# Stores issued by ScalarE on a queue of their own, loads left to SyncE

## The chip, the cores and the metric

The kernel runs on one core of one Trainium2 chip. The metric is the device time of one execution in microseconds (us), smaller being better. The profiled execution has a span, from its first to its last instruction, and a time of its own that lies a little above the span.

## The reference

The input x has 32 images of 112 x 112 pixels and 96 channels, all float32. Each image is group-normalized in 32 groups of three channels; a depthwise 5 x 5 convolution gives a gate, and the gate, the normalized value and x are put together:

```python
def _gn(v, G=32, eps=1e-5):
    g = v.reshape(B_, H_, W_, G, C_ // G)
    m = jnp.mean(g, axis=(1, 2, 4), keepdims=True)
    s = jnp.var(g, axis=(1, 2, 4), keepdims=True)
    return ((g - m) / jnp.sqrt(s + eps)).reshape(v.shape)

# conv: depthwise, 5 x 5, SAME, of n = _gn(x)
gate = conv(n) * alpha + bias
out = x + gate * n + n
```

## The kernel before

The work is cut into 64 units. A unit is one group (three channels) of 16 images; it lies in SBUF as 128 partitions x 12 jobs x 16 images x 28 patches. A job is a strip of the image for one channel, and two jobs make a pair, so a unit has six pairs. A unit's x comes in three chunks of four jobs (two pairs) each: 128 partitions x 1792 float32, 7168 bytes in a partition, 917,504 bytes in all. Each chunk is loaded by one DMA, changed in place, and stored by one DMA. So a unit moves three loads and three stores, and every second unit the taps of a new group (128 x 504 float32, 258,048 bytes).

The tile `x` has five slots, a unit in each. Unit u lies in slot u % 5, so the loads of unit u + 4 go into the slot that unit u - 1 has left, and each of its chunks waits until the same chunk of u - 1 is stored (`x_stored[slot][c]`).

The engines do this for a unit u:

- VectorE (DVE) takes statistics of 16 images by `bn_stats` (L228), three units ahead: in the loop over u it runs those of u + 3 between the six gates of u. The first of them waits for all three chunks of u + 3. A gate (L284) computes t = (conv + bias + 1) * g of a pair from PSUM. Between them stand the short operations that turn moments into scale and shift for u + 2.
- TensorE (PE) averages the moments (L347) and makes the convolution of a pair with 32 matmuls (L380).
- ScalarE (ACT) normalizes: 16 ACTIVATEs (L199) write g of unit u + 1 in the loop over u. The first waits for the scale and shift of u + 1 and for the last gate of u - 1, whose g slot it overwrites; PE waits for the last of the 16 (`g_ready`). Then comes the square root for u + 2 (L192), and for even u the scaling of the next group's taps (L186, three ACTIVATEs).
- GpSimd (POOL) adds t to x in place, one operation a pair (L464), and counts `pair_added`.
- SyncE (SP) issues all DMAs, on one queue. In its loop over u it issues, in this order: the store of chunk 1 of u - 1, the load of chunk 0 of u + 4, the store of chunk 2 of u - 1, the load of chunk 1 of u + 4, in odd units the taps, the store of chunk 0 of u, the load of chunk 2 of u + 4. A store (L130) waits for the two pairs of its chunk to be added, a load (L123) for the store that frees its place. What waits at the head of this queue holds all that stands behind it.

Of the kernel before, what the change touches and what calls it, by code (L numbers as in the profile page):

```python
# [25 lines left out]
UNIT_IMAGES = 16  # L26
UNITS_PER_GROUP = IMAGES // UNIT_IMAGES
UNITS = GROUPS * UNITS_PER_GROUP
JOBS = STRIPS * GROUP_CH
JOB = UNIT_IMAGES * PATCHES  # L30
PAIRS = JOBS // 2
CHUNKS = 3
CHUNK_JOBS = JOBS // CHUNKS
CHUNK_PAIRS = CHUNK_JOBS // 2
RUN = 512 // UNIT_IMAGES

X_SLOTS = 5
G_SLOTS = 2
# [12 lines left out]
def build(nc, x_in, taps_in, masks_in, alpha_in, bias_in, matrices_in, out):  # L51
# [5 lines left out]
    with ExitStack() as ctx:  # L57
        def sb(name, shape):
            return ctx.enter_context(nc.sbuf_tensor(name, shape, fp32))

        def sem(name):
            return ctx.enter_context(nc.semaphore(name))

        x = sb("x", [P, X_SLOTS, JOBS, UNIT_IMAGES, PATCHES])
# [29 lines left out]
        x_stored = [[sem(f"x_stored{s}_{c}") for c in range(CHUNKS)] for s in range(X_SLOTS)]  # L94
# [10 lines left out]
        coefficients_ready = sem("coefficients_ready")  # L105
        dve_step = sem("dve_step")
        g_ready = sem("g_ready")
# [3 lines left out]
        pair_gated = sem("pair_gated")  # L111
        pair_added = sem("pair_added")
# [3 lines left out]
        @block.sync  # L116
        def _(sp):
            def load(u, c):
                slot, visit = u % X_SLOTS, u // X_SLOTS
                if visit:  # L120
                    sp.wait_ge(x_stored[slot][c], visit * 16)
                jobs = slice(c * CHUNK_JOBS, (c + 1) * CHUNK_JOBS)
                sp.dma_start(x[:, slot, jobs].rearrange("p n b j -> p (n b j)"),  # L123
                             x_in[u, :, c, :]).then_inc(x_loaded[slot][c], 16)

            def store(u, c):
                slot = u % X_SLOTS
                sp.wait_ge(pair_added, u * PAIRS + (c + 1) * CHUNK_PAIRS)
                jobs = slice(c * CHUNK_JOBS, (c + 1) * CHUNK_JOBS)
                sp.dma_start(out[u, :, c, :],  # L130
                             x[:, slot, jobs].rearrange("p n b j -> p (n b j)")
                             ).then_inc(x_stored[slot][c], 16)

            def load_taps(group):
                if group >= W_SLOTS:
                    sp.wait_ge(weights_ready, group - W_SLOTS + 1)
                sp.dma_start(taps[:, group % W_SLOTS].rearrange("p c e m -> p (c e m)"),
                             taps_in[group]).then_inc(taps_loaded[group % W_SLOTS], 16)

            load(0, 0)  # L140
            sp.dma_start(matrices[:], matrices_in).then_inc(constants_loaded, 16)
            sp.dma_start(masks[:], masks_in).then_inc(constants_loaded, 16)
            sp.dma_start(alpha[:], alpha_in.to_broadcast([P, 1])).then_inc(constants_loaded, 16)
            sp.dma_start(bias[:], bias_in.to_broadcast([P, 1])).then_inc(constants_loaded, 16)
            load(0, 1)
            load(0, 2)
            load_taps(0)
            for u in range(1, X_SLOTS):
                for c in range(CHUNKS):
                    load(u, c)  # L150
                if u == 1:
                    load_taps(1)
            for u in range(UNITS):
                ahead = u + X_SLOTS - 1
                more = u >= 1 and ahead < UNITS
                if u >= 1:
                    store(u - 1, 1)
                if more:
                    load(ahead, 0)
                if u >= 1:  # L160
                    store(u - 1, 2)
                if more:
                    load(ahead, 1)
                if u % 2 == 1 and u // 2 + 2 < GROUPS:
                    load_taps(u // 2 + 2)
                store(u, 0)
                if more:
                    load(ahead, 2)
            store(UNITS - 1, 1)
            store(UNITS - 1, 2)  # L170
            for slot in range(X_SLOTS):
                visits = (UNITS - slot + X_SLOTS - 1) // X_SLOTS
                for c in range(CHUNKS):
                    sp.wait_ge(x_stored[slot][c], visits * 16)

        @block.scalar
        def _(act):
            def scale_taps(group):

                slot = group % W_SLOTS  # L180
                act.wait_ge(taps_loaded[slot], (group // W_SLOTS + 1) * 16)
                if group >= W_SLOTS:
                    act.wait_ge(pair_convolved, (group - W_SLOTS + 1) * UNITS_PER_GROUP * PAIRS)
                for variant in range(VARIANTS):
                    blocks = weights[:, slot, variant, :, FIRST:].rearrange("p c (e k) -> p c e k", k=HALF)
                    last = nc.scalar.activation(blocks[:, :, :, 0:MAIN], taps[:, slot], ACT.Copy,  # L186
                                                scale=tap_scale[:, variant:variant + 1])
                last.then_inc(weights_ready, 1)

            def root(u):  # L190
                act.wait_ge(var_ready, u + 1)
                nc.scalar.activation(std[:], var_ps, ACT.Sqrt, bias=eps[:, 0:1]).then_inc(std_ready, 1)  # L192

            def normalize(u):
                act.wait_ge(coefficients_ready, u + 1)
                if u >= G_SLOTS:
                    act.wait_ge(pair_gated, (u - G_SLOTS + 1) * PAIRS)
                for b in range(UNIT_IMAGES):
                    last = nc.scalar.activation(  # L199
                        g[:, u % G_SLOTS, :, b, 1:1 + PATCHES], x[:, u % X_SLOTS, :, b, :], ACT.Identity,  # L200
                        scale=rstd[:, u % 2, b:b + 1], bias=shift[:, u % 2, b:b + 1])
                last.then_inc(g_ready, 1)

            act.wait_ge(scales_ready, 1)
            act.wait_ge(cleared, 3)
            scale_taps(0)
            root(0)
            normalize(0)
            root(1)
            for u in range(UNITS):  # L210
                if u + 1 < UNITS:
                    normalize(u + 1)
                if u + 2 < UNITS:
                    root(u + 2)
                if u % 2 == 0 and u // 2 + 1 < GROUPS:
                    scale_taps(u // 2 + 1)

        @block.vector
        def _(dve):
# [365 lines left out]
```

## Time and profile before

| | before |
|---|---|
| runs, median (lowest to highest) | 1005.0 us (1001.43 to 1012.38) |
| profiled execution, own time | 1005.59 us |
| its span | 1003.8 us |
| granted TensorE clock, mean share | 0.997 |
| PE busy | 944.1 us, 94% |
| DVE busy | 932.1 us, 93% |
| POOL busy | 803.8 us, 80% |
| ACT busy | 659.8 us, 66% |
| moved by DMA | 362.73 MB, mean 361 GB/s |

Busy times are shares of the span. The matmuls are pipelined and their ends are modelled, so PE's figure is no measure of its peak. Issuing a DMA and waiting on a semaphore do not count as busy.

### The profile page before, as it was taken

Reading aid. Unit: us, or ns where it says so; the run is one execution under the profiler, and the core shown is the slowest. Engines: PE = TensorE matmul, PEld = TensorE weight load, DVE = VectorE, ACT = ScalarE, POOL = GpSimd, SP = SyncE. Lnnn points to the kernel's source line nnn. Section 1 sums busy time; section 2 is a strip of 40 time slices with the busy share of each in tenths; the row PEclk is TensorE's granted clock in tenths of the full one; section 3 lists DMA queues with packets and bytes.
Section 4 is the critical chain, followed back from the end, with each engine's and each line's share of the span. In section 5 each row is a group of like instructions: output and inputs, shape, how many; then the busy total and the mean of one; then the engine's idle time right before and its main releaser. Section 6 shows DMA issues by size and latency. Waiting matters only on the chain.

```text
span 1003.8 us, 32329 instructions
## 1 busy us (share of the span) xinstructions
PE 944.1 (94%) x13824; PEld 613.9 (61%) x13824; DVE 932.1 (93%) x1989; ACT 659.8 (66%) x1186; POOL 803.8 (80%) x388
## 2 busy tenths in 40 slices
PE   0799999999999999999999999999999999999996
PEld 0466565666656655665665666565566666666675
DVE  5899989999999999999999999999999999999963
ACT  2666766766866766775665866766866766776770
POOL 0288888888888888887888888888888888888887
PEclk9999999999999999999999999999999999999998
DMA  9699999999999999999999999999999999999754
GB/s 352 257 339 369 356 357 375 391 394 372 385 382 382 374 375 371 382 379 378 367 354 376 374 386 388 369 368 378 368 382 384 378 392 380 384 377 380 294 206 199
DMA packets 60623, 362.73 MB, mean 361 GB/s; under 512 B 7104, under 2 KB 11328, under 8 KB 60480
## 3 DMA queue, kind: packets, MB, share of 16 engines
q1 hardware_dynamic: 60480, 360.67, 94.1%
q8 instruction: 108, 1.77, 0.7%
q14 instruction: 35, 0.29, 0.1%
HBM read 184.49 MB, written 176.16 MB: 359 GB/s over the span
## 4 chain that ended last, share of the span: by engine, by line
DVE 54%; DMA 27%; issue 7%; POOL 6%; PE 4%; SPq 0%; POOLq 0%; DVEq 0%; ACT 0%
DVE moments L228 26%; DVE t L284 23%; DMA x<-x_in 15%; DMA out<-x 12%; POOL x L464 6%; PE conv L380 4%; DVE moments L247 1%; DVE scratch L261 1%; DVE scratch L266 1%; DVE rstd L271 1%; DVE rstd_raw L257 1%; DVE scratch L239 1%; DVE offset L239 0%; PE averages L347 0%; DVE square_sum L252 0%
## 5 line engine op out<-in xcount | busy, mean ns | idle before, releaser
L464 POOL TENSOR_TENSOR x<-x,t 128x896 f32<-128x896 f32 x384 | 803.6, 2100 | 195.5 <-DVE t L284 194.9
L380 PE MATMUL conv<-g,weights 64*64 64x448 f32 (+1 forms) x12288 | 938.7, 450 | 15.4 <-DVE t L284 12.4
L380 PEld LDWEIGHTS conv<-g,weights 64*64 64x64 f32 x12288 | 581.1, 133 | 316.0 <-issue 191.0
L199 ACT ACTIVATE g<-x,shift,rstd 128x336 f32<-128x336 f32 x1024 | 581.5, 663 | 221.1 <-DVE t L284 218.7
L228 DVE BATCH_NORM_STATS2 moments<-x 128x6 f32<-128x336 f32 x1024 | 453.3, 496 | 24.2 <-DMA x<-x_in 23.1
L284 DVE SCALAR_TENSOR_TENSOR t<-conv,bias_plus_one,g 128x896 f32<-128x896 f32 x384 | 436.7, 1137 | 18.2 <-PE conv L380 17.9
L347 PEld LDWEIGHTS averages<-moments,matrices 64*64 64x64 f32 x1024 | 49.9, 136 | 39.0 <-issue 19.1
L192 ACT ACTIVATE std<-averages,eps 128x16 f32<-128x16 f32 x64 | 17.5, 273 | 85.1 <-PE averages L347 85.1
L347 PE MATMUL averages<-moments,matrices 64*64 64x16 f32 x1024 | 46.1, 204 | 27.4 <-DVE moments L228 27.3
L186 ACT ACTIVATE weights<-taps,tap_scale 128x504 f32<-128x504 f32 x96 | 61.4, 704 | 0.0
L347 PEld LDWEIGHTS averages<-square_sum,matrices 64*64 64x64 f32 x512 | 31.7, 134 | 26.9 <-DVE square_sum L252 22.6
L347 PE MATMUL averages<-square_sum,matrices 64*64 64x16 f32 x512 | 34.5, 201 | 9.4 <-DVE square_sum L252 9.2
L257 DVE RECIPROCAL rstd_raw<-std 128x16 f32<-128x16 f32 x64 | 15.1, 236 | 2.5 <-ACT std L192 2.5
L252 DVE TENSOR_REDUCE square_sum<-moments 128x16 f32<-128x64 f32 x64 | 14.1, 220 | 2.2
L239 DVE TENSOR_TENSOR scratch<-moments,averages 128x32 f32<-128x32 f32 x64 | 12.5, 196 | 2.9 <-PE averages L347 2.9
L247 DVE SCALAR_TENSOR_TENSOR moments<-scratch,offset 128x32 f32<-128x32 f32 x64 | 13.0, 204 | 2.2
L266 DVE SCALAR_TENSOR_TENSOR scratch<-scratch,rstd_raw 128x16 f32<-128x16 f32 x64 | 11.7, 182 | 2.2
L261 DVE SCALAR_TENSOR_TENSOR scratch<-averages,rstd_raw 128x16 f32<-128x16 f32 x64 | 11.7, 182 | 2.2
L271 DVE SCALAR_TENSOR_TENSOR rstd<-scratch,rstd_raw 128x16 f32<-128x16 f32 x64 | 11.1, 174 | 2.2
L276 DVE SCALAR_TENSOR_TENSOR shift<-averages,rstd 128x16 f32<-128x16 f32 x64 | 11.1, 174 | 2.2
L239 DVE TENSOR_TENSOR offset<-moments,averages 128x32 f32<-128x32 f32 x64 | 12.0, 188 | 0.0
L186 ACT ACT_TABLE_LOAD x1 | 1.3, 1283 | 13.0 <-DMA taps<-taps_in 13.0
(10 smaller groups left out, 5.9 us busy)
## 6 DMA issues: line engine op xcount, KB each, us to landing
x<-x_in SPq DMA_DIRECT2D x192, 896.0 KB, 7.7
out<-x SPq DMA_DIRECT2D x192, 896.0 KB, 7.2
taps<-taps_in SPq DMA_DIRECT2D x32, 252.0 KB, 8.0
matrices<-matrices_in SPq DMA_DIRECT2D x1, 64.0 KB, 4.2
masks<-masks_in SPq DMA_DIRECT2D x1, 1.5 KB, 4.0
alpha<-alpha_in SPq DMA_DIRECT2D x1, 0.5 KB, 4.1
bias<-bias_in SPq DMA_DIRECT2D x1, 0.5 KB, 5.4
```

The source lines that it names most:

```text
L186: last = nc.scalar.activation(blocks[:, :, :, 0:MAIN], taps[:, slot], ACT.Copy, scale=tap_scale[:, variant:variant + 1])
L199: last = nc.scalar.activation(g[:, u % G_SLOTS, :, b, 1:1 + PATCHES], x[:, u % X_SLOTS, :, b, :], ACT.Identity, scale=rstd[:, u % 2, b:b + ...
L228: last = nc.vector.bn_stats(moments[:, u % 2, b].rearrange("p e n -> p (e n)"), x[:, slot, :, b, :])
L239: last = nc.vector.tensor_tensor(into, moments[:, u % 2, :, :, 1], mean_ps.unsqueeze(2).to_broadcast([P, UNIT_IMAGES, 2]), ALU.subtract)
L247: nc.vector.scalar_tensor_tensor(moments[:, u % 2, :, :, 0], offset_ps, float(BN_COUNT), offset[:], ALU.mult, ALU.mult).then_inc(dve_step, 1)
L257: nc.vector.reciprocal(rstd_raw[:], std[:]).then_inc(dve_step, 1)
L261: nc.vector.scalar_tensor_tensor(newton_a, var_ps, EPS, rstd_raw[:], ALU.add, ALU.mult).then_inc(dve_step, 1)
L266: nc.vector.scalar_tensor_tensor(newton_b, newton_a, -0.5, rstd_raw[:], ALU.mult, ALU.mult).then_inc(dve_step, 1)
L284: nc.vector.scalar_tensor_tensor(t[:, pair % T_SLOTS], conv[pair % PSUM_PAIRS][:, :, :, 0:PATCHES].rearrange("p n b j -> p (n b) j"), bias ...
L347: return nc.tensor.matmul(columns[into * HALF:(into + 1) * HALF], matrices[inputs, matrix, :], values[inputs], start=start, stop=stop)
L380: return nc.tensor.matmul(conv[pair % PSUM_PAIRS][into * HALF:(into + 1) * HALF, j, :, first:last], weights[inputs, u // UNITS_PER_GROUP % ...
L464: nc.gpsimd.tensor_tensor(xp, xp, tp, ALU.add).then_inc(pair_added, 1)
```

## The change

The three stores of a unit leave SP's program and go into ACT's, so they are issued from ACT's own hardware queue. ACT's 16 normalizes are cut into runs of 4, 9 and 3. After the first four it issues the store of chunk 2 of u - 1, after nine more the store of chunk 0 of u, and at the end of the loop's body, behind the square root and the scaling of taps, the store of chunk 1 of u. Each store waits for the same `pair_added` as before. SP keeps the loads and the taps: for each u from 1 on the three loads of u + 4, then in odd units the taps. The waits of the loads are the same.

```diff
-            for u in range(UNITS):
+            for u in range(1, UNITS):
                 ahead = u + X_SLOTS - 1
-                more = u >= 1 and ahead < UNITS
-                if u >= 1:
-                    store(u - 1, 1)
-                if more:
-                    load(ahead, 0)
-                if u >= 1:
-                    store(u - 1, 2)
-                if more:
-                    load(ahead, 1)
+                if ahead < UNITS:
+                    for c in range(CHUNKS):
+                        load(ahead, c)
                 if u % 2 == 1 and u // 2 + 2 < GROUPS:
                     load_taps(u // 2 + 2)
-                store(u, 0)
-                if more:
-                    load(ahead, 2)
-            store(UNITS - 1, 1)
-            store(UNITS - 1, 2)
...
+            def store(u, c):
+                slot = u % X_SLOTS
+                act.wait_ge(pair_added, u * PAIRS + (c + 1) * CHUNK_PAIRS)
+                jobs = slice(c * CHUNK_JOBS, (c + 1) * CHUNK_JOBS)
+                act.dma_start(out[u, :, c, :],
+                             x[:, slot, jobs].rearrange("p n b j -> p (n b j)")
+                             ).then_inc(x_stored[slot][c], 16)
...
             for u in range(UNITS):
                 if u + 1 < UNITS:
-                    normalize(u + 1)
+                    normalize(u + 1, range(0, 4))
+                if u >= 1:
+                    store(u - 1, 2)
+                if u + 1 < UNITS:
+                    normalize(u + 1, range(4, 13))
+                store(u, 0)
+                if u + 1 < UNITS:
+                    normalize(u + 1, range(13, 16))
                 if u + 2 < UNITS:
                     root(u + 2)
                 if u % 2 == 0 and u // 2 + 1 < GROUPS:
                     scale_taps(u // 2 + 1)
+                store(u, 1)
+            store(UNITS - 1, 2)
```

On ACT, one even unit of the loop before the change (L199 are the normalizes, L192 the square root, L186 the scaling of taps, in brackets what each waits for):

```order
L199 ACTIVATE g<-x,shift,rstd 128x12x28 [waits pair_gated,coefficients_ready]
L199 ACTIVATE g<-x,shift,rstd 128x12x28 x15
L192 ACTIVATE std<-averages,eps 128x16 [waits var_ready]
L186 ACTIVATE weights<-taps,tap_scale 128x3x3x56 [waits pair_convolved,taps_loaded0]
L186 ACTIVATE weights<-taps,tap_scale 128x3x3x56 x2
```

The same place after it (L189 are now the normalizes, L173 the square root, L167 the scaling, L179 the stores, which stand between them):

```order
L189 ACTIVATE g<-x,shift,rstd 128x12x28 [waits pair_gated,coefficients_ready]
L189 ACTIVATE g<-x,shift,rstd 128x12x28 x3
L179 DMA out<-x 128x1792 [waits pair_added]
L189 ACTIVATE g<-x,shift,rstd 128x12x28 x9
L179 DMA out<-x 128x1792 [waits pair_added]
L189 ACTIVATE g<-x,shift,rstd 128x12x28 x3
L173 ACTIVATE std<-averages,eps 128x16 [waits var_ready]
L167 ACTIVATE weights<-taps,tap_scale 128x3x3x56 [waits pair_convolved,taps_loaded0]
L167 ACTIVATE weights<-taps,tap_scale 128x3x3x56 x2
L179 DMA out<-x 128x1792 [waits pair_added]
```

The order of the ACTIVATEs among themselves is the same; two stores stand ahead of the last normalize, and so ahead of `g_ready`.

On SP, one unit before the change; the digits of a semaphore's name are slot and chunk:

```order
L130 DMA out<-x 128x1792 [waits pair_added]
L123 DMA x<-x_in 128x1792 [waits x_stored2_0]
L130 DMA out<-x 128x1792 [waits pair_added]
L123 DMA x<-x_in 128x1792 [waits x_stored2_1]
L137 DMA taps<-taps_in 128x504 [waits weights_ready]
L130 DMA out<-x 128x1792 [waits pair_added]
L123 DMA x<-x_in 128x1792 [waits x_stored2_2]
```

The same unit after it (L129 are the taps):

```order
L123 DMA x<-x_in 128x1792 [waits x_stored2_0]
L123 DMA x<-x_in 128x1792 [waits x_stored2_1]
L123 DMA x<-x_in 128x1792 [waits x_stored2_2]
L129 DMA taps<-taps_in 128x504 [waits weights_ready]
```

No load stands behind a store any more, and the taps stand behind all three loads of their unit instead of behind two.

## Rows read from the trace of the kernel before

**Rows 1.** The page: busy us; queue: packets, MB, share; group: busy, mean ns | idle.

```profile
PE 944.1 (94%) x13824; PEld 613.9 (61%) x13824; DVE 932.1 (93%) x1989; ACT 659.8 (66%) x1186; POOL 803.8 (80%) x388
...
q1 hardware_dynamic: 60480, 360.67, 94.1%
...
L199 ACT ACTIVATE g<-x,shift,rstd 128x336 f32<-128x336 f32 x1024 | 581.5, 663 | 221.1 <-DVE t L284 218.7
```

**Rows 2.** The page, the chain that ended last, by engine.

```profile
DVE 54%; DMA 27%; issue 7%; POOL 6%; PE 4%; SPq 0%; POOLq 0%; DVEq 0%; ACT 0%
```

**Rows 3.** All waits: who waited for whom, us in total, times, longest.

```profile
DVE moments L228 <- DMA x<-x_in: 23.1, 24, 4.0
```

**Rows 4.** The same view for SP's queue, L130 stores, L123 loads.

```profile
SPq L130 <- POOL x L464: 488.0, 192, 29.1
SPq L123 <- DMA out<-x: 332.4, 173, 4.2
```

**Rows 5.** DVE in order of time (start, us): first gates of units 0 and 61.

```profile
41.30 1.13 DVE L284 SCALAR_TENSOR_TENSOR t<-conv,bias_plus_one,g 128x896 f32<-128x896 f32 x1
...
957.10 1.14 DVE L284 SCALAR_TENSOR_TENSOR t<-conv,bias_plus_one,g 128x896 f32<-128x896 f32 x1
```

**Rows 6.** Busy time by stretch: its bounds, length, engines, clock, DMA share, GB/s.

```profile
core 0: us, PE busy (x) PEld busy (x) DVE busy (x) ACT busy (x) POOL busy (x), PEclk, DMA share, GB/s
20.00:34.00 14.00, 3.92 (x44) 2.80 (x46) 9.26 (x31) 9.61 (x18) 0.00 (x0) 1.00 1.01 419
...
52.60:57.80 5.20, 5.07 (x80) 3.05 (x74) 5.06 (x14) 2.58 (x6) 3.99 (x3) 1.00 1.01 352
...
64.20:72.80 8.60, 8.47 (x133) 5.75 (x127) 8.46 (x20) 3.34 (x8) 7.11 (x4) 1.00 1.01 413
100.00:950.00 850.00, 827.88 (x12220) 531.62 (x12216) 817.91 (x1752) 583.27 (x1051) 710.30 (x340) 1.00 0.99 375
...
430.79:445.40 14.61, 14.50 (x220) 9.95 (x216) 14.40 (x32) 11.17 (x22) 12.56 (x7) 1.00 0.98 377
...
476.32:490.94 14.62, 14.50 (x220) 9.71 (x216) 14.41 (x32) 9.38 (x19) 12.55 (x7) 1.00 0.99 389
```

**Rows 7.** Two pieces of the chain in order of time: start, us, what.

```profile
402.41 6.49 DMA out<-x
408.91 8.18 DMA x<-x_in
```

**Rows 8.** SP's queue in order of time: start, us, what it issues.

```profile
46.91 5.21 SPq L130 DMA_DIRECT2D out<-x  x2
52.17 0.43 SPq L123 DMA_DIRECT2D x<-x_in  x1
...
417.39 0.34 SPq L130 DMA_DIRECT2D out<-x  x1
...
419.67 1.09 SPq L137 DMA_DIRECT2D taps<-taps_in  x1
421.80 0.34 SPq L130 DMA_DIRECT2D out<-x  x1
423.84 0.33 SPq L123 DMA_DIRECT2D x<-x_in  x1
...
429.40 0.33 SPq L123 DMA_DIRECT2D x<-x_in  x1
```

**Rows 9.** All engines in order of time, around one unit's normalizes; in brackets idle before.

```profile
415.28 9.09 ACT L199 ACTIVATE g<-x,shift,rstd 128x336 f32<-128x336 f32 x16 [2.63 <-DVE t L284]
...
419.67 2.11 POOL L464 TENSOR_TENSOR x<-x,t 128x896 f32<-128x896 f32 x1 [0.24 <-DVE t L284]
...
425.08 4.79 PE L380 MATMUL conv<-g,weights 64*64 64x448 f32 x64
...
430.10 2.52 PE L380 MATMUL conv<-g,weights 64*64 64x448 f32 x32 [0.23 <-DVE t L284]
...
433.07 1.14 DVE L284 SCALAR_TENSOR_TENSOR t<-conv,bias_plus_one,g 128x896 f32<-128x896 f32 x1
```

More of the change, by code:

```diff
@@ L124, in load @@
                              x_in[u, :, c, :]).then_inc(x_loaded[slot][c], 16)
[L126 to L132, printed above, removed]
             def load_taps(group):
@@ L192, in root, with normalize @@
                 nc.scalar.activation(std[:], var_ps, ACT.Sqrt, bias=eps[:, 0:1]).then_inc(std_ready, 1)
[L194 to L198, printed above, removed]
+            def store(u, c):
[5 more added lines that the diff above has]
+                             ).then_inc(x_stored[slot][c], 16)
+            def normalize(u, images):
+                if images[0] == 0:
+                    act.wait_ge(coefficients_ready, u + 1)
+                    if u >= G_SLOTS:
+                        act.wait_ge(pair_gated, (u - G_SLOTS + 1) * PAIRS)
+                for b in images:
                     last = nc.scalar.activation(
@@ L201, in normalize @@
                         scale=rstd[:, u % 2, b:b + 1], bias=shift[:, u % 2, b:b + 1])
-                last.then_inc(g_ready, 1)
+                if images[-1] == UNIT_IMAGES - 1:
+                    last.then_inc(g_ready, 1)
             act.wait_ge(scales_ready, 1)
@@ L207, in _ @@
             root(0)
-            normalize(0)
+            normalize(0, range(UNIT_IMAGES))
             root(1)
```

## The prediction

> **What bounds the kernel now.** I read the page first. PE and DVE are both busy for over nine tenths of the span, and the one DMA queue keeps the 16 engines at 94% [rows 1]; the chain that ended last is made of DVE and DMA [rows 2]. So the question is which of the two sets the pace of a unit. The gates say how long a unit lasts: the first gate of unit 0 starts at 41.30 and that of unit 61 at 957.10 [rows 5], 915.8 us for 61 units, 15.01 us each. A unit in which DVE never waits takes 14.61 us, with DVE busy for 14.40 of them [rows 6]; that is DVE's floor. The 0.40 us between the two, 61 times, is 24 us, and nearly all of it is DVE's wait for a load, 23.1 us in 24 waits [rows 3]. More than 24 us can't be won.
>
> Why are loads late? A unit moves six chunks of 917,504 bytes and half of a taps transfer of 258,048 bytes, 5.634 MB. Between 100 and 950 us the DMA engines are busy at a share of 0.99 and move 375 GB/s [rows 6]: 5.634 MB at 375 GB/s is 15.02 us, just the unit as it is. To keep up with DVE's 14.61 us they would have to move 386 GB/s. So in the middle of the kernel the DMA engines are full, and DVE is only a little faster than they are. The waits of DVE are what is left when both run at nearly the same pace.
>
> The loop that a late load goes through can be followed in the chain. The store of a chunk 2 is issued at 402.41 and lands 6.49 us later; the load into its place is issued at 408.91 and lands 8.18 us later, at 417.09 [rows 7]. A chunk alone takes 2.18 us at the 419 GB/s of the stretch that has loads only [rows 6]; the rest of these latencies is mostly standing behind other chunks.
>
> **What the change moves, part by part.** *Issuing.* SP waited 488.0 us for POOL, 192 times, once for every store, and 332.4 us for stores to land, 173 times [rows 4]. It was not busy issuing: a store takes 0.34 us and a load 0.33 [rows 8]. In the steady part a store left as soon as its pair was added: POOL's add that starts at 419.67 ends at 421.78 [rows 9], and the store is issued at 421.80 [rows 8]. So stores can't leave earlier than they did, and the hold of a load behind a waiting store is worth nothing there. It is worth something only at the start. The two first stores are one piece from 46.91 to 52.12, and the first load behind them goes at 52.17 [rows 8]; the first of them, issued at 46.91, needs at least the 2.18 us of a chunk alone, so the load could go from 49.1 on. That is between 0 and 3.1 us earlier, once; I take the middle, -1.5 us.
>
> *Stores that leave later.* ACT's 16 normalizes run from 415.28 to 424.37 [rows 9], 0.57 us apart. Four are done at about 417.6, and the store of chunk 2, issued at 417.39 before [rows 8], leaves then: +0.2 us. Nine more and an issue put the store of chunk 0 at about 423.1 instead of 421.80: +1.3 us. The store of chunk 1 comes behind the square root and, in even units, the taps, and is later too. The loads behind chunks 0 and 1 have cover: DVE waits only for the last of the three, and the load of chunk 2 that starts at 423.84 stands 5.6 us ahead of the next unit's chunk 0 at 429.40 [rows 8], which itself has two more loads behind it before DVE asks for any. So one or two us there cost nothing. The 0.2 us of chunk 2 lies on the loop. If the DMA engines are full it is hidden, since the chunk would stand in line anyway; if not, it is 0.2 times 61, 12 us, less what a shorter line gives back.
>
> *Later g.* Two issues now stand ahead of the last normalize. Each takes 0.34 us and ends an overlap of one ACTIVATE with the next, of 0.09 us (0.66 us long [rows 1], 0.57 apart), so it costs 0.43: 0.86 us in all. The cover: PE starts the first convolution that needs this g at 425.08, 0.71 us after the last normalize; PE then waits 0.23 us for DVE at 430.10; and its product is done at 432.62, 0.45 us before the gate that reads it, at 433.07 [rows 9]. That is 1.39 us against 0.86: nothing. Bounds: an issue that follows another closely took 1.09 us [rows 8], which would make it 2 x 1.18 = 2.36 us, 0.97 beyond the cover.
>
> *Two queues in place of one.* No row shows both queues at work, so this is the open price, and it is bounded by rates. Loads alone ran at 419 GB/s. A store with a load issued right behind it, the queue empty before, ran at 352; a stretch of alternate stores and loads already in line ran at 413; the steady part at 375, single units at 377 and 389 [rows 6]. In GB/s the bounds are so 352 and, since DVE's floor takes over, 386; in us a unit 16.01 and 14.61, over 61 units +60 and -24. I take 375, the row of the same mix over 850 us.
>
> The Trainium skill says (DMA: Bandwidth & Descriptors, Issuing engines are not separate DMA queues) that DMAs of different issuing engines run on the same 16 DMA engines, and that issuing from several saves sequencer time alone. By that rule the sum is the start's 1.5 us; the full DMA share in the steady part agrees with the premise.
>
> **Sum.** The profiled execution took 1005.6 us over a span of 1003.8. With -1.5 at the start and nothing in the units it would be 1004.1. The median of the runs shown lies 0.6 us below the profiled one, so 1003.5; I say 1003. Its own range is 994 to 1014, plus or minus 0.17 us a unit, or a rate of 371 to 379.
>
> **The rivals.** *The mix on each DMA engine gets smoother; faster.* The share is 0.99 in the middle but 1.01 where the queue ran without holes [rows 6]: some two hundredths are holes, 0.3 us of a unit of 15.01, 18 us in all. And a load of chunk 2 need not stand behind a store that nobody waits for. If the rate rises to 383 a unit takes 14.71 and the time is 1003 - 18 = 985; the floor gives 981. For it: the unit at 389 GB/s, and that a load and a store share the engines and not a line. Against it: the bytes are the same and the engines are full. The skill's page Perfetto Trace Analysis (DMA Optimizations) recommends one engine for inputs and another for outputs, for a more dynamic spread; it would come out on this side.
>
> *Reads and writes mixed more finely; slower.* With one queue each DMA engine moves its part of a whole load, then of a whole store. With two it can take turns. The stretch where a load was issued closely behind a store lost 16% against loads alone, 352 to 419 [rows 6]. If finer turns cost as much as that, a unit takes 16.01 us: 1003 + 60 = 1063. If they cost a quarter of the way, 369 GB/s, it is 15.27, +15: 1018; half way, 363, it is 15.52, +31: 1034. It decides from about 371 GB/s down. Against it: the stretch at 413, of the same kinds in turn. The skill says that a DMA engine goes round its queues packet by packet (DMA: Bandwidth & Descriptors, Queues, rings and completion order); no run here shows it yet.
>
> *ACT is too late; slower.* If an issue costs 1.18 us on ACT, DVE loses 0.97 us in each unit; a unit then lasts 14.61 + 0.97 = 15.58 instead of 15.01, as the wait for loads is hidden in it: +35, 1038. It decides from 1.79 us for the pair, where 14.61 plus the excess passes 15.01. Against it: 0.34 us in nearly all rows of SP's queue.
>
> **How the numbers follow.** No change in the rate: 0.40. Smoother: 0.29. Finer mixing that costs: 0.24. ACT too late: 0.07. A measurement of this kernel can tell about 1%, 10 us, from no change. Faster by over 1%, below 995: nearly all of the second case and the edge of the first, 0.28. Slower by over 1%, above 1015: most of the third and fourth, 0.28. Within 1%: 0.44. The range reaches down to 985, where the smoother case lies, and leaves the floor's 981 out; upward to 1035, half way of the mixing case, and leaves its far end out; about 1 in 10 on each side.
>
> **What will show it.** The DMA share and rate between 100 and 950 us: 0.99 and 371 to 379 if I am right; 382 or more for the smoother case, with DVE's wait for loads below 8 us; under 370 for the mixing case, with that wait above 35 us. ACT's 16 normalizes should take about 9.9 us instead of 9.09, and no new wait of PE or DVE on ACT should appear; with ACT too late, PE's convolutions wait for L189 and gates for PE. The first load after the initial ones should start between 49.1 and 52.1. The prediction is wrong if the two queues change what a packet costs, for which no row speaks.

## The result and the profile after

| | before | after |
|---|---|---|
| runs, median (lowest to highest) | 1005.0 us (1001.43 to 1012.38) | 1040.65 us (1036.63 to 1058.38) |
| profiled execution | 1005.59, span 1003.8 | 1051.44, span 1049.6 |
| DVE busy | 932.1 us | 933.1 us |

The change made the kernel slower: the ratio is 1.0357, with a 95% interval of 1.0313 to 1.0401. The forecast of 1003 missed it, and so did its range, which ended at 1035. Medians here and below are over all runs of a kernel, but a ratio leaves out runs more than 1.5% above the fastest of the same kernel. The profiled execution is one of the longer ones: it took 46 us more than the one of before, while the medians are 36 us apart.

The page of the kernel after, against [rows 1]: busy us; the queues with packets, MB and share; the group of the normalizes.

```profile
PE 955.6 (91%) x13824; PEld 608.5 (58%) x13824; DVE 933.1 (89%) x1989; ACT 670.2 (64%) x1186; POOL 803.3 (77%) x388
...
q1 hardware_dynamic: 32832, 184.50, 50.5%
q10 hardware_dynamic: 27648, 176.17, 41.3%
...
L189 ACT ACTIVATE g<-x,shift,rstd 128x336 f32<-128x336 f32 x1024 | 592.0, 663 | 267.8 <-DVE t L284 217.5
```

DVE is busy for as long as before, and a normalize takes the same 663 ns. The queues q1 (loads) and q10 (stores) share what q1 carried alone. The chain that ended last tells more; by engine, against [rows 2], it is now:

```profile
DVE 42%; DMA 38%; PE 7%; issue 5%; ACT 5%; POOL 2%; SPq 0%; POOLq 0%; DVEq 0%; ACTq 0%
```

DMA rose from 27 to 38% of it, and DVE fell from 54 to 42. Which wait grew stands in the view of all waits (who waited for whom: us in total, times, longest):

```profile
DVE moments L228 <- DMA x<-x_in: 66.8, 37, 4.0
ACT g L189 <- POOL x L464: 37.2, 20, 5.3
...
DVE t L284 <- PE conv L380: 20.0, 21, 1.4
```

The span grew by 45.8 us, and DVE's wait for loads grew by 43.7, from 23.1 [rows 3] to 66.8. That is the whole loss of this execution but 2 us. DVE's wait for PE is as good as unchanged (17.9 before), so g does not come too late. ACT's wait for POOL is new; it is the second suspect below.

The time by stretch, against [rows 6], same columns:

```profile
100.00:950.00 850.00, 794.41 (x11568) 496.63 (x11564) 774.92 (x1659) 561.99 (x996) 671.80 (x322) 0.99 0.96 357
```

The rate fell from 375 to 357 GB/s. The gates of units 0 and 61 [rows 5] are now these:

```profile
41.05 1.15 DVE L284 SCALAR_TENSOR_TENSOR t<-conv,bias_plus_one,g 128x896 f32<-128x896 f32 x1
...
1002.94 1.13 DVE L284 SCALAR_TENSOR_TENSOR t<-conv,bias_plus_one,g 128x896 f32<-128x896 f32 x1
```

961.89 us for 61 units are 15.77 us each, against 15.01. The shortest unit still takes 14.62: DVE's floor has not moved, only the number of units that miss it. Two late loads in the chain, start, us, what, against [rows 7]:

```profile
638.45 9.45 DMA out<-x
647.92 7.59 DMA x<-x_in
...
685.29 10.57 DMA out<-x
695.88 8.98 DMA x<-x_in
```

17.0 and 19.6 us from a store's issue to the landing of the load into its place, where [rows 7] had 14.7.

### The loop of chunk 2, measured

Four quantities are worked out from the trace's landings and packets, here and for all experiments below.

- **Allowance.** From the issue of the store of chunk 2 to the moment when DVE could start the statistics that need the load into its place, in units in which nothing is late: 14.29 us in both kernels.
- **Loop.** That store's latency plus the load's, mean of 53 units. Before 6.60 + 8.09 + 0.02 = 14.71 us, with a standard deviation of 0.79 and a longest of 16.7. After 7.75 + 8.27 + 0.02 = 16.04, with 1.32 and 19.6.
- **Issue rules.** A store leaves about 0.03 us after POOL's add and a load 0.02 us after the store that frees its place has landed, in both kernels.
- **On the engines.** From a chunk's first packet to its last 2.5 us before; after it 4.7 (loads) and 4.3 (stores). The mean packet of 7168 bytes took 300 ns before; after it 333 (loads) and 281 (stores), 307 together.

Before, the loop exceeded the allowance by 0.42 us; after, it exceeds it by 1.75, and its spread is larger. Most of the growth is in the store, 6.60 to 7.75. In 52 units in the middle of both kernels the load of chunk 2 landed last of the three, so this is the loop that DVE waits for.

A unit does not lose the whole excess. It lost 0.40 us before (15.01 less 14.61) and 1.15 after (15.77 less 14.62). A wait in one unit makes the next loop's allowance longer by as much: in the 19 of these units that did not wait after the change, it was 16.4 us on average. And the spread makes waits even where the mean would fit. An estimate from the loop's mean and spread above, drawn at random, with each wait equal to the loop less 14.29 less the wait before it, gives 0.39 and 1.09 us a unit, close to both.

The chunks under way are 3.0 on average in both kernels (between 100 and 800 us). At the same number under way a longer latency and a lower rate are two sides of one thing, so this alone does not say which limits. But the DMA share fell from 0.99 to 0.96: the engines had more holes, not fewer. The runs with more room, below, decide it.

### The profile page after: what moved, and what is told of

It reads as the page before. It is cut to its first block, busy times and chain, and to the rows that moved or that the text cites. A ratio compares the mean times of both kernels' runs of the same rounds, so it can differ in the third digit from the quotient of the medians.

```text
span 1049.6 us, 32329 instructions
## 1 busy us (share of the span) xinstructions
PE 955.6 (91%) x13824; PEld 608.5 (58%) x13824; DVE 933.1 (89%) x1989; ACT 670.2 (64%) x1186; POOL 803.3 (77%) x388
## 4 chain that ended last, share of the span: by engine, by line
DVE 42%; DMA 38%; PE 7%; issue 5%; ACT 5%; POOL 2%; SPq 0%; POOLq 0%; DVEq 0%; ACTq 0%
DMA x<-x_in 20%; DVE moments L228 19%; DVE t L284 19%; DMA out<-x 18%; PE conv L380 7%; ACT g L189 5%; POOL x L464 2%; DVE moments L247 1%; DVE scratch L261 1%; DVE scratch L266 1%; DVE rstd L271 1%; DVE rstd_raw L257 1%; PE averages L347 0%; DVE scratch L239 0%; DVE offset L239 0%
## 5 line engine op out<-in xcount | busy, mean ns | idle before, releaser
L380 PE MATMUL conv<-g,weights 64*64 64x448 f32 (+1 forms) x12288 | 948.3, 452 | 44.7 <-DVE t L284 41.9
L380 PEld LDWEIGHTS conv<-g,weights 64*64 64x64 f32 x12288 | 570.6, 133 | 360.8 <-issue 212.6
L189 ACT ACTIVATE g<-x,shift,rstd 128x336 f32<-128x336 f32 x1024 | 592.0, 663 | 267.8 <-DVE t L284 217.5
L228 DVE BATCH_NORM_STATS2 moments<-x 128x6 f32<-128x336 f32 x1024 | 453.3, 496 | 67.0 <-DMA x<-x_in 66.8
L173 ACT ACTIVATE std<-averages,eps 128x16 f32<-128x16 f32 x64 | 17.5, 273 | 74.4 <-PE averages L347 74.4
L167 ACT ACTIVATE weights<-taps,tap_scale 128x504 f32<-128x504 f32 x96 | 61.4, 704 | 0.0
L347 PE MATMUL averages<-square_sum,matrices 64*64 64x16 f32 x512 | 34.5, 201 | 14.7 <-DVE square_sum L252 14.4
L252 DVE TENSOR_REDUCE square_sum<-moments 128x16 f32<-128x64 f32 x64 | 14.1, 220 | 2.2
```

The lines of the kernel that those rows point to most:

```text
L189: last = nc.scalar.activation(g[:, u % G_SLOTS, :, b, 1:1 + PATCHES], x[:, u % X_SLOTS, :, b, :], ACT.Identity, scale=rstd[:, u % 2, b:b + ...
L228: last = nc.vector.bn_stats(moments[:, u % 2, b].rearrange("p e n -> p (e n)"), x[:, slot, :, b, :])
L347: return nc.tensor.matmul(columns[into * HALF:(into + 1) * HALF], matrices[inputs, matrix, :], values[inputs], start=start, stop=stop)
L380: return nc.tensor.matmul(conv[pair % PSUM_PAIRS][into * HALF:(into + 1) * HALF, j, :, first:last], weights[inputs, u // UNITS_PER_GROUP % ...
```

## The experiments

All ratios are against the kernel before, run on the same chip beside it (its medians lay between 1002.8 and 1006.3 us).

### ACT's burden alone

```diff
+            def mark(u, c):
+                act.wait_ge(pair_added, u * PAIRS + (c + 1) * CHUNK_PAIRS)
+                act.dma_start(mark_tile[:, 3 * u + c], matrices_in[0:16, 0, 0:16]).then_inc(marked, 16)
...
+                    normalize(u + 1, range(0, 4))
+                if u >= 1:
+                    mark(u - 1, 2)
```

and `mark(u, 0)`, `mark(u, 1)` where the change has its other stores. So ACT waits where the changed kernel waits and issues a small DMA there (16 x 64 bytes); the stores themselves stay on SP.

> The kernel before, all loads and stores on SP's queue as they were, but ACT waits at the three places of the changed kernel for the same pair_added and issues there a small DMA of its own (16 partitions x 64 bytes into a scratch tile, 192 of them, 0.2 MB in all). It has ACT's part of the change without moving a store. Theory A, ACT is held up by its waits and its issues and passes that on by a late g: most of the change's +36 us, so 1025 to 1040. Theory B, the loss comes from loads and stores taking turns on two queues: within 5 us of the kernel before, 1000 to 1010, DVE's wait for loads near 23 us.

1005.36 us, ratio 0.9981 (0.9939 to 1.0023). The waits of this kernel:

```profile
DVE moments L246 <- DMA x<-x_in: 22.0, 26, 4.4
...
ACT g L206 <- POOL x L482: 7.6, 5, 5.1
```

So three waits and three issues a unit on ACT cost nothing. ACT's 37.2 us of waiting for POOL come with the loss and don't cause it: 19 of the 20 end 5 us after a stall of DVE in the same unit, which made POOL's add late (the other is at the start). How ACT manages is seen in the kernel after, POOL and ACT in order of time (ACTq is ACT's sequencer):

```profile
447.07 4.16 POOL L464 TENSOR_TENSOR x<-x,t 128x896 f32<-128x896 f32 x2 [1.22 <-DVE t L284]
...
447.08 2.36 ACT L189 ACTIVATE g<-x,shift,rstd 128x336 f32<-128x336 f32 x4 [4.45 <-DVE t L284]
449.20 0.34 ACTq L179 DMA_DIRECT2D out<-x  x1
449.59 4.04 ACT L189 ACTIVATE g<-x,shift,rstd 128x336 f32<-128x336 f32 x7
453.37 0.34 ACTq L179 DMA_DIRECT2D out<-x  x1
453.53 2.90 ACT L189 ACTIVATE g<-x,shift,rstd 128x336 f32<-128x336 f32 x5
```

The first of POOL's two adds ends about 449.2, and the store leaves at 449.20, while ACT is still in its fourth normalize, until 449.44. The second store leaves at 453.37, between what the code places as number 13 and 14, when the engine has started only 11. The sequencer runs ahead of the engine, so the store does not wait for the normalizes written ahead of it. All 16 take 9.35 us here (447.08 to 456.43) and 9.43 as the median of units 5 to 59, instead of 9.09 [rows 9].

### How much goes with which part

Three kernels move one part each. In the first only `store(u - 1, 2)` goes to ACT; in the second only `store(u, 0)` and `store(u, 1)`; in the third chunk 2's stores and its loads both go to ACT, the loads behind the last normalize:

```diff
+                    normalize(u + 1, range(13, 16))
+                if u >= 1 and u + X_SLOTS - 1 < UNITS:
+                    load(u + X_SLOTS - 1, 2)
```

> Only the stores of chunk 2 go to ACT's queue (after four normalizes); those of chunks 0 and 1 stay on SP in the order of before. Theory B (taking turns on two queues lengthens the loop store of chunk 2, load of chunk 2, or costs in each packet): a third of the stores moved gives a third to all of the loss, 1015 to 1040. If the place in line is all that counts, the store of chunk 2, alone on its queue, passes the loads in line and lands sooner than its 6.6 us: faster, 990 to 1000. Theory A (ACT's waits): chunk 2's wait is over by the time that ACT gets there, so no loss, 1005.

> The stores of chunks 0 and 1 go to ACT's queue at the places of the change, the store of chunk 2 stays on SP. The loads that go with it are unchanged. Theory B by place in line: the stores that nobody waits for take turns with the load of chunk 2 that DVE waits for, while the store of chunk 2 still stands behind loads; loss like that of the change, 1025 to 1045. Theory A: ACT is held at the store of chunk 0 after a stall of DVE, so also most of the loss, 1025 to 1040. With e1 and e2 the two come apart.

> Chunk 2 has the second queue for itself: ACT issues its stores (after four normalizes) and its loads (after all sixteen), SP keeps chunks 0 and 1 and the taps. Both halves of the loop that ends DVE's wait then take turns with the others instead of standing behind them. If the loop's latency sets the loss, the loop falls from 14.7 to 11 to 13 us and the time comes to 985 to 1000. If mixing reads and writes costs in every packet, the rate falls to 357 to 365 GB/s all the same and the time is 1020 to 1045.

| on ACT | us | ratio (interval) | unit | loop of chunk 2 | DVE's wait for loads |
|---|---|---|---|---|---|
| nothing (before) | 1005.0 | 1 | 15.01 | 14.71 | 23.1 |
| store 2 | 1019.70 | 1.0122 (1.0075 to 1.0169) | 15.28 | 15.37 | 39.0 |
| stores 0, 1 | 1044.53 | 1.0326 (1.0232 to 1.0421) | 15.71 | 15.64 | 62.5 |
| all stores (after) | 1040.65 | 1.0357 (1.0313 to 1.0401) | 15.77 | 16.04 | 66.8 |
| store 2, load 2 | 1060.01 | 1.0479 (1.0389 to 1.0569) | 15.93 | 16.10 | 72.3 |

The waits of the three in the same order:

```profile
DVE moments L242 <- DMA x<-x_in: 39.0, 30, 4.1
```

```profile
DVE moments L240 <- DMA x<-x_in: 62.5, 34, 4.1
```

```profile
DVE moments L249 <- DMA x<-x_in: 72.3, 38, 4.4
...
ACT std L187 <- DMA out<-x: 51.7, 19, 4.8
```

Each split costs, and loop and wait grow with the ratio. It is no matter of loads against stores: in the fourth row of the table q1 holds all loads and in the last each queue holds both kinds, and that is the slowest, though ACT's 51.7 us behind the load may add a cost of their own there. In the second row the loop's own store went to ACT and the cost was the smallest.

The last row missed what was expected of it, in time and in loop. A chunk alone on a queue is not served sooner: the store of chunk 2 took 6.60 us before, 7.6 in the second row and 8.2 in the last.

### Is it the bandwidth of two queues?

A copy without any compute, three chunks a unit from `x_in` through `x` to `out`, tells. Each store waits for its load and each load for its store; 15 chunks circulate. One kernel has all on SP, the other the stores on ACT:

```diff
             for k in range(N):
-                store(sp, k)
                 if k >= DEPTH and k + AHEAD < N:
                     load(sp, k + AHEAD)
...
+            for k in range(N):
+                store(act, k)
```

> All compute is left out (no gates, adds, statistics, taps or constants; out is a copy of x): SP alone loads and stores the 192 chunks in the same 917,504-byte transfers through the same five slots, alternately, a load waiting for the store six transfers back. It measures what the mix of loads and stores costs on one queue with always several in line. 352 MB: at 375 GB/s 940 us, at the 386 GB/s that DVE would need 913, at 419 GB/s 841. If the mixed rate of 375 in the kernel is the DMA engines' own limit for this mix: 930 to 950. If the kernel's engines slow the packets: under 900.

> The same as the one-queue copy, but the stores are issued by ACT on its queue, each as soon as its load has landed. If a mix taken in turns costs in each packet (mean 307 ns in the changed kernel to 299.5 before, 2.5%), it is 2% or more slower than the one-queue copy. If the packets' cost is the same and the loss in the kernel comes only from the order in which the transfers land, both are within 1%.

836.12 us and 833.21, the second with the two queues. Both moved 426 GB/s, with packets of 272 ns. The windows 100 to 700 us of the two, in this order:

```profile
100.00:700.00 600.00, 0.00 (x0) 1.00 1.02 426
```

```profile
100.00:700.00 600.00, 0.00 (x0) 1.00 1.02 426
```

A chunk took 2.14 us from first to last packet on one queue and 4.27 on two: the queues take turns, at no loss of rate. So in a copy mixing reads and writes more finely has no price of its own. And the DMA engines can move 426 GB/s in this mix; the 375 of before at a share of 0.99 was not their limit.

With as few chunks as the kernel has under way, three, it is the same comparison (`X_SLOTS = 1`, `DEPTH = 1`):

> The pure copy again (all compute left out), but with one slot for x, so that exactly three chunks go round, as many as are under way in the full kernels (6 transfers of 7.4 us in 15.0 us). One queue: store, load, store, load, a load waiting for the store two transfers back. First in, first out; time per transfer = latency / 3. It has 384 transfers; if the DMA engines stay full, 835 us as with fifteen chunks. If three under way are too few to fill them, 950 to 1000 us, so that the kernel's 375 GB/s is a matter of how much is under way and not of compute.

> The same three chunks going round, the stores on ACT's queue. Theory turns (a load and a store that overlap each take twice as long on the DMA engines, 4.3 us from first to last packet instead of 2.15, and land together): slower than its one-queue twin by 2 to 10%. Theory that compute beside it makes the difference: the two are equal within 1%.

897.04 us on one queue (878.63 to 908.26; too scattered for a ratio) and 901.42 on two (ratio 0.8892). The windows, in this order:

```profile
100.00:700.00 600.00, 0.00 (x0) 1.00 1.01 389
```

```profile
100.00:700.00 600.00, 0.00 (x0) 1.00 1.00 392
```

So few transfers under way do lower the rate, from 426 to about 390, and packets then show 290 to 295 ns. One queue and two differ by less than their scatter of 2 to 3%, where 2 to 10% slower was expected of two. This does not clear the turns in the kernel, though: here the queues took them less. A chunk took 3.1 us (loads) and 2.8 (stores) from first to last packet with two queues, against 2.3 with one; in the kernel after it took 4.7 and 4.3. The share reads 1.00 all the same: it counts the time in which packets are on the engines, and packets get longer when few transfers are under way.

### Is it the compute's traffic?

Next the kernels before and after with ACT writing one of 28 patches and PE one of 16 images in each instruction; DVE's and POOL's work in the units, the counts and the waits stay. What is no longer written is cleared once by DVE, which moves the first gate from about 41 to 49.3 us in both. The edit on ACT:

```diff
-                        g[:, u % G_SLOTS, :, b, 1:1 + PATCHES], x[:, u % X_SLOTS, :, b, :], ACT.Identity,
+                        g[:, u % G_SLOTS, :, b, 1:2], x[:, u % X_SLOTS, :, b, 0:1], ACT.Identity,
```

> The kernel before with ACT's normalizes cut to one of 28 patches and PE's convolution matmuls to one of 16 images; the rest of g and of the convolution stays zero, so the output is not the reference's. Every instruction, wait, DVE and POOL operation is kept, so the loads and stores are issued by the same rules at DVE's pace. Theory: the traffic of ACT and PE on SBUF stretches the DMA packets (300 ns to 295 in the copy with three under way). Then this one comes to 980 to 992. Theory: three transfers under way are what limits, whatever runs beside them: 998 to 1008, as the kernel before.

> The same cut made in the changed kernel. Traffic theory: most of the +36 us goes, 985 to 1000. Turns theory (two queues alone spread the landings in the five-slot loop): the ratio to its one-queue twin stays near 1.03, so 1030 to 1045. In between, 1010 to 1025, both have a part.

1006.25 us, ratio 1.0017 (0.9988 to 1.0046), and 1049.68, ratio 1.0438 (1.0379 to 1.0496). Loops 14.82 and 15.84, waits for loads 23.1 and 57.4. Between 100 and 950 us ACT was busy for 340 us instead of 562 and PE for 401 instead of 794 in the second, and the loss is all there, 43 us between the two: neither their traffic nor a late g is needed for it.

### Give the loop more room

If the loss is a loop longer than its allowance, more allowance must give it back, at the same loop. In the light kernels the first statistics go behind gate 1, 1.05 us later, or behind gate 2, 2.1 us later:

```diff
                 gate(u, 0)
-                if far < UNITS:
-                    statistics(far, range(0, 3))
                 gate(u, 1)
                 if far < UNITS:
-                    statistics(far, range(3, 6))
+                    statistics(far, range(0, 6))
```

> The same edit in the light two-queue kernel. Its loop is 15.8 us, sd 1.3. With 1.05 us more allowance: about 1 us less wait in each of the units that wait, 1005 to 1025. Rate theory: no change, 1045 to 1055.

> The light two-queue kernel with two gates, the second and the third, ahead of the first statistics: DVE asks for the loads 2.1 us later. Loop against allowance (15.8 against 16.3): 990 to 1005. Rate theory: 1045 to 1055.

| two queues, light | us | ratio (interval) | loop | DVE's wait for loads |
|---|---|---|---|---|
| as it is | 1049.68 | 1.0438 (1.0379 to 1.0496) | 15.84 | 57.4 |
| 1.05 us more | 1032.95 | 1.0232 (1.0176 to 1.0287) | 16.12 | 45.6 |
| 2.1 us more | 1016.74 | 1.0108 (1.0054 to 1.0161) | 16.05 | 10.1 |

The wait of the last kernel and its window:

```profile
DVE moments L228 <- DMA x<-x_in: 10.1, 13, 1.9
```

```profile
100.00:950.00 850.00, 405.93 (x12200) 377.36 (x12200) 821.25 (x1757) 352.60 (x1040) 698.24 (x339) 1.00 0.99 376
```

The loop did not shorten, and still the rate rose to 376 with the same two queues. Each step gave back 16 to 17 us, less than expected of it: both kernels ended above the top of their ranges, 1025 and 1005. The second step itself lifted the shortest unit from 14.61 to 14.84, about 0.23 x 61 = 14 us, so the last kernel stands near its new floor: its units took 15.04 us.

The real kernels with a sixth slot have a whole unit more of allowance, 28.9 us. The edit is `X_SLOTS = 6`, on the kernel after and on the kernel before:

> The changed kernel with six slots. Loop too long: all of the loss goes, 980 to 988, the same as one queue with six slots. Packets that cost more by 2.5% (unit at 307 ns x 48 and taps, 15.2 us): 1010 to 1025, while the one-queue version stays at 995 to 1005.

> The kernel before with six slots for x instead of five: each load has a whole unit, 14.6 us, more. If the loss of both kernels is a loop that is too long for its five slots, DVE's wait for loads goes to the start alone: 980 to 985. If the DMA engines' rate sets the pace (375 GB/s), the waits come back once the extra slot is used up: 995 to 1005.

**The kernel after with six slots took 983.56 us (983.00 to 984.74), ratio 0.9793 (0.9734 to 0.9852)**: faster than the kernels before and after. Its chain, its one wait for a load, and its window:

```profile
DVE 79%; issue 12%; PE 6%; DMA 1%; POOL 1%; SPq 0%; POOLq 0%; DVEq 0%; ACT 0%
```

```profile
DVE moments L228 <- DMA x<-x_in: 4.2, 1, 4.2
```

```profile
100.00:800.00 700.00, 694.10 (x10344) 472.29 (x10340) 689.93 (x1483) 498.34 (x888) 602.00 (x288) 1.00 1.01 387
```

A unit takes 14.635 us, the floor, though the loop is longer, 17.61 us. 3.6 chunks are under way and the rate between 100 and 800 us is 387. So two queues and their turns do not hold this kernel to 357 GB/s once the loop has room.

The kernel before with six slots was expected at 980 to 985 us, or at 995 to 1005 if a rate limits, and became slower instead: ratio 1.0258 (1.0135 to 1.0380), runs from 1023.7 to 1049.7 us. SP's waits, against [rows 4], in the trace of its slowest run:

```profile
SPq L123 <- DMA out<-x: 679.6, 172, 6.8
SPq L130 <- POOL x L464: 140.8, 52, 23.9
```

In SP's program each load still waits for a store that was issued only shortly ahead of it, and the next store stands behind that load. The loads' waits double and 140 of 192 stores no longer wait for POOL: they are issued late, held by a load at the head of SP's queue. They left 12.3 us after the add on average in units 4 to 56, and this eats the room. From POOL's add of chunk 2 to the moment when DVE could use the new load there were 31.3 us; less 12.3 that leaves 19.0, for a loop of 18.6 with its spread. If that is so, issuing each load a unit later, when its place is long free, cures it:

```diff
-                ahead = u + X_SLOTS - 1
-                more = u >= 1 and ahead < UNITS
+                ahead = u + 4
+                more = u >= 2 and ahead < UNITS
```

> One queue, stores on SP as before, six slots, but the loads of unit u + 4 in the loop over u, as with five slots. A load then takes the place of unit u - 2, stored a unit ago, and never waits at the head of the queue. Theory latency: the loop has 14 us more and nothing blocks the stores: 979 to 985, DVE's wait for loads near 4 us, like the changed kernel with six slots. Theory rate (one queue moves no more than 375 GB/s in this kernel): 995 to 1005.

993.46 us, ratio 0.9872 (0.9827 to 0.9918). SP's wait and DVE's:

```profile
SPq L130 <- POOL x L464: 754.4, 192, 23.9
```

```profile
DVE moments L228 <- DMA x<-x_in: 11.3, 11, 4.2
```

All 192 stores wait for POOL again, and leave 0.03 us after the add, and no load waits. So the trap is real and this opens it. But the time lies between what was expected from the loop, 979 to 985, and from a rate, 995 to 1005. DVE still met 10 late loads of chunk 2 in the units. One queue is 10 us behind two, 993.5 to 983.6, measured on two chips, and the intervals of the two ratios overlap slightly; the traces say the same, 14.78 us a unit to 14.64. Why it is behind is not shown.

One run stands against the plain rule that more room helps, the light kernel on one queue with 1.05 us more:

> The light one-queue kernel with one edit: DVE makes the second gate of a unit ahead of the first three statistics, not behind them, so it asks for the three loads 1.05 us later in the unit. All else is kept, the cuts in ACT's and PE's work too. Theory, the wait is what the loop store of chunk 2, load of chunk 2 (14.8 us, sd 0.9) exceeds its allowance by: 14.2 us becomes 15.3, and most of the wait goes: 984 to 992. Theory, the DMA engines' rate at three under way (377 GB/s) sets the pace: 1000 to 1010 as before.

1053.38 us, ratio 1.0378 (1.0293 to 1.0462): slower, where 984 to 992 was expected from the loop. Its SP waits look like those of the kernel before with six slots (again the slowest run):

```profile
SPq L123 <- DMA out<-x: 659.8, 175, 6.6
SPq L130 <- POOL x L463: 209.2, 114, 35.9
```

The trap is only part of this one at most: its stores left 0.9, 0.2 and 0.1 us late on average (chunks 0, 1, 2), not 12. DVE waits because the loop itself is 17.9 us long, on an allowance of 15.35, and why it is longer than the 14.8 of the same kernel without the edit is not shown. So two queues gained from more room in all three runs that gave it, and one queue gained only where no load waited at its head. What the two slow kernels share is not explained: they moved 353 and 354 GB/s, with packets of about 318 ns and 3.4 chunks under way. A copy on one queue in which each load waits for the store two places before it (`DEPTH = 2`) was to show it:

> The pure copy (all compute left out) with one queue and fifteen chunks, but a load waits for the store two transfers back instead of six, as in the one-queue kernel with six slots, whose stores fell behind. If the wait at the head of the queue is what held that kernel at 353 GB/s, this copy moves 350 to 400 GB/s, 880 to 1000 us; if it is compute, 835 us.

It did not: 835.58 us, 426 GB/s, as fast as the free copy. With 5.4 chunks under way a load that waits at the head of the queue cost nothing in the copy.

## Why the prediction was wrong

- **What bounds the kernel: the reading that failed first.** DVE's floor of 14.61 and the 24 us above it were right; the shortest unit after is 14.62, and the best version reached 14.635. But "the DMA engines are full" was read from the share of 0.99 and 375 GB/s. The same engines moved 387 GB/s in this kernel with six slots and 426 in the copies, at shares of 1.01 and 1.02. The kernel was bound by DVE and the loop of chunk 2 (14.71 us on an allowance of 14.29), and 375 was what three chunks under way gave at that latency. The section had the loop in hand and put it aside as "mostly standing behind other chunks".
- **Two queues in place of one: the term that was mis-sized.** The sum took 375 GB/s, unchanged. It measured 357, in a range bounded by 352 and 386: 0.76 us a unit instead of 0, +46 us in the profiled execution, +36 in the medians. What the term left out is that two queues change the latency of each chunk: the loop of chunk 2 grew from 14.71 to 16.04 us where it had no slack. That the turns on the DMA engines lengthen it is argued, not shown.
- **Issuing.** Right. Stores gained nothing from leaving SP's queue, and the loads' first gain came: the first load after the initial ones started at 50.62 (52.17 before), within the 49.1 to 52.1 named, 1.55 us earlier against the -1.5 taken.

```profile
50.62 8.00 SPq L123 DMA_DIRECT2D x<-x_in  x2
```

- **Stores that leave later.** Wrong, without effect on the sum. They leave 0.03 us after the add as before, chunk 0 too, where +1.3 us was foreseen, since ACT's sequencer is ahead of its engine.
- **Later g.** Right in its result, nothing, and too dear in its price: 0.34 us for the 16 normalizes (9.43 less 9.09), not 0.86.
- **The rivals.** The sign was that of the mixing case, and both its signs came: a rate under 370 and a wait above 35 us. Its price for 357 GB/s would be 5.634 MB / 357 = 15.78 us a unit, the 15.77 measured, but that agrees for any cause, since both come from the same bytes and time. Its reason was not borne out: fine turns cost nothing in the copies, and with six slots the same two queues moved 387. The chance of 0.24 for it was too small because the reason was argued away with "the stretch at 413", which speaks of rates only. ACT too late was wrong, as the burden alone shows. The smoother mix did not come either; the kernel got faster only with a slot more, by slack in the loop.
- **The rule on issuing engines** (the Trainium skill, DMA: Bandwidth & Descriptors, Issuing engines are not separate DMA queues) holds for the bandwidth in the copies, 426 GB/s with one and with two. As a forecast of the time it failed here, since the two queues changed the latency of single chunks.

What stays open: why two queues lengthen the loop in the kernel (14.7 to 16.0) and not in the copy with three chunks (14.1 and 14.0), in which the queues took turns less. A candidate, argued only: with turns a chunk's landing depends on what comes up beside it, so chunks land more unevenly, and DVE, which paces the stores, passes each delay on. For it: the spread of the loop rose from 0.79 to 1.32, and the share of time with only two chunks under way from 6 to 13%. Nor is it settled why the two one-queue kernels that got slower with more room have packets of 318 ns.

## What to carry to other kernels

A second DMA queue brought no bandwidth here; it changed when single transfers land. Before splitting loads from stores, compare the loop through a buffer (store issued, store landed, load landed, with its spread) with the time until the reader comes: without slack the split cost 3.6% here; with one buffer more it won 2.1%, and one queue with the same buffers, its loads kept from holding its stores, won 1.3%. A buffer more on one queue without that care lost 2.6%. A DMA share of 0.99 with three transfers under way is no proof of a full DMA; look at how many are under way, and what the same mix moves in a copy.

## What the runs showed of the hardware

- The busy share of the DMA engines read 0.99 at 375 GB/s, 1.01 at 387 and 1.02 at 426: a packet of 7168 bytes took 300 ns, 296 and 272.
- Two queues take turns: in the copy with many chunks under way one of 917,504 bytes is on the engines for 4.27 us instead of 2.14, at 426 GB/s both times. In the kernel loads then showed 333 ns a packet and stores 281, where one queue had 295 and 304.
- ACT's sequencer issued a store while its engine still had earlier ACTIVATEs to do, up to two that stand ahead of it in the code; two issues of 0.34 us each lengthened the 16 normalizes around them by 0.34 us in all.
